# Channel tiles of a Mamba block's input projection taken in pairs by Strassen's product

**Trace summary.** How to read it: one execution, slowest core, us unless ns; L and a number is a source line. 1 busy time by engine, 2 the same in 40 slices (tenths; PEclk the granted TensorE clock), 3 DMA queues, 4 the chain that set the end, 5 groups by cost and what they waited for, 6 DMA issues and landing times.

```text
span 756.1 us, 12695 instructions; the slowest of 8 cores (749.3 to 756.1 us)
## 1 busy us (share of the span) xinstructions
PE 721.8 (95%) x3697; PEld 610.1 (81%) x3697; DVE 497.1 (66%) x614; ACT 507.1 (67%) x773; POOL 538.6 (71%) x397
## 2 busy tenths in 40 slices
PE   2989989999999999999999999999999999999986
PEld 2868778788888888888888888888888888888765
DVE  5588857675576667565666667565666667566576
ACT  4575558768756788568756787558755777577853
POOL 2566667658883898568873897668874897578983
PEclk9999999999999999999999999999999999999989
DMA  8324521312330243222330244122230244022342
GB/s 197 105 84 143 195 85 39 146 59 88 117 140 29 84 139 114 83 61 80 112 140 29 85 140 147 50 81 86 85 140 29 83 140 168 29 85 85 111 140 84
DMA packets 21091, 76.30 MB, mean 101 GB/s; under 512 B 2720, under 2 KB 3104, under 8 KB 20000
## 3 DMA queue, kind: packets, MB, share of 16 engines
q1 hardware_dynamic: 19728, 67.03, 27.1%
q10 hardware_dynamic: 1296, 8.45, 3.1%
HBM read 75.15 MB, written 0.33 MB: 100 GB/s over the span
## 4 chain that ended last, share of the span: by engine, by line
PE 83%; DVE 6%; issue 4%; ACT 3%; DMA 2%; POOL 1%; DVEq 0%; ACTq 0%; SPq 0%; POOLq 0%
PE proj L1059 47%; PE bank L1039 10%; PE bank L1120 10%; PE flip L1190 6%; PE bank L1128 3%; DVE u L921 2%; PE flip L1192 2%; DMA raw<-weights 1%; PE bank L1059 1%; PE proj L1161 1%; PE bank L1133 1%; DMA u<-x 1%; ACT w_hi L511 1%; POOL w_lo L429 1%; PE proj L1023 0%
## 5 line engine op out<-in xcount | busy, mean ns | idle before, releaser
L429 POOL TENSOR_TENSOR w_lo<-raw,w_hi 128x512 fp32r<-128x512 f32 x231 | 301.3, 1333 | 73.2 <-ACT w_hi L511 73.2
L921 DVE SCALAR_TENSOR_TENSOR u<-proj,cv,u 128x1021 f32<-128x1021 f32 (+2 forms) x216 | 276.5, 1280 | 79.3 <-ACT u L551 63.0
L473 POOL TENSOR_TENSOR xw_lo<-xw,xw_hi 128x896 fp32r<-128x896 f32 x62 | 132.0, 2130 | 87.9 <-ACT xw_hi L611 87.3
L1059 PE MATMUL proj<-xn_hi,w_lo 128*128 128x512 f32 x584 | 160.9, 397 | 5.9 <-DVE u L921 5.8
L511 ACT ACTIVATE w_hi<-raw 128x512 fp32r<-128x512 f32 x244 | 137.1, 622 | 39.8 <-DMA raw<-weights 39.6
L1059 PE MATMUL proj<-xn_lo,w_hi 128*128 128x512 f32 x584 | 157.1, 391 | 0.0
L1059 PE MATMUL proj<-xn_hi,w_hi 128*128 128x512 f32 x584 | 156.6, 390 | 0.0
L1059 PEld LDWEIGHTS proj<-xn_hi,w_lo 128*128 128x128 f32 x584 | 107.3, 189 | 27.8 <-issue 7.4
L1059 PEld LDWEIGHTS proj<-xn_lo,w_hi 128*128 128x128 f32 x584 | 110.2, 189 | 23.7
L1059 PEld LDWEIGHTS proj<-xn_hi,w_hi 128*128 128x128 f32 x584 | 109.6, 188 | 23.2
L714 ACT ACTIVATE u<-u 128x1024 f32<-128x1024 f32 x68 | 72.0, 1059 | 80.7 <-DVE u L921 80.4
(11 more groups left out here) (167 smaller groups left out, 861.1 us busy)
## 6 DMA issues: line engine op xcount, KB each, us to landing
raw<-weights SPq DMA_DIRECT2D x122, 512.0 KB, 3.7
cum_rows<-cum_rows_all ACTq DMA_DIRECT2D x8, 1024.0 KB, 7.0
u<-x SPq DMA_DIRECT2D x4, 256.0 KB, 4.5
th<-x SPq DMA_DIRECT2D x2, 256.0 KB, 7.1
x_dt<-x SPq DMA_DIRECT2D x2, 256.0 KB, 7.6
seg<-x SPq DMA_DIRECT2D x1, 256.0 KB, 3.6
out<-acc SPq DMA_DIRECT2D x1, 256.0 KB, 2.0
rows<-head_rows SPq DMA_DIRECT2D x1, 192.0 KB, 10.2
```

The costliest lines, as they stand in the source:

```text
L429: pool.tensor_tensor(w_lo[:, j % RING, :], raw[:, j % (2 * RAW_PAIRS), :], w_hi[:, j % RING, :].bitcast(F32), ALU.subtract).then_inc(lo_po ...
L473: pool.tensor_tensor(xw_lo[:, :, c:c + P], xw[:, t % 2, :].rearrange("p (z c) -> p z c", c=P), xw_hi[:, :, c:c + P].bitcast(F32), ALU.subt ...
L921: dve.scalar_tensor_tensor(out=u[n % 2][:, back:S], in0=proj[n % 2][:, 0:S - back], scalar=cv[:, 5 * n + j:5 * n + j + 1], in1=u[n % 2][:, ...
L1059: last = mm(d, a[:, k, :], v[:, k, cols], start=(j == 0 and k == 0), stop=(j == 2 and k == KT - 1))
```

**Starting point.**

| | us |
|---|---|
| time, median of 2 runs | 764.84 (757.04 to 772.65) |
| the profiled execution | 757.64 |
| its span, slowest core | 756.1 (cores 749.3 to 756.1) |
| PE busy | 721.8 (95%) |
| PEld busy | 610.1 (81%) |
| DVE busy | 497.1 (66%) |
| ACT busy | 507.1 (67%) |
| POOL busy | 538.6 (71%) |
| granted TensorE clock, mean | 0.992 |

**Reference program.**

```python
# S = 1024 rows, HID = 512, H = 128 heads of HP = 64, N = 128, G = 8 groups, INTER = 8192
xn = layernorm(x)
proj = einsum('bsd,ed->bse', xn, in_proj_w)      # gate | hBC | dt
hBC = silu(causal_conv4(hBC) + conv_b)           # 4 taps for each channel
Y_diag = einsum('bzlhn,bzshn,bhzls,bzshp->bzlhp', Cc, Bc, L, xch)     # own chunk of 128 rows
Y_off  = einsum('bzlhn,bzhpn,bhzl->bzlhp', Cc, prev, exp(A_cum))      # chunks before it
g = (Y + hs * D) * silu(gate)
s = (g * rsqrt(mean_group(g * g) + EPS) * norm_w) @ out_proj_w.T
ff = (silu(xn @ W_gate.T) * (xn @ W_up.T)) @ W_down.T
return x + s * silu(ff)
```

**Patch.** From tile 12 on, tiles are projected in pairs: the two tiles' weights and the two halves of the 1024 rows make 2x2 blocks (each block of weights covers 256 of the 512 inputs), and Strassen's product in Winograd's form computes them with seven block products of six matmuls each, where there were eight. The sums of the input blocks are built once, in slots 8 to 12, by VectorE and split by ScalarE and GpSimd. The sums of the weight blocks are built for each pair by VectorE (four of 128x256), and split too. Sums of products are kept in PSUM: ScalarE copies one half to the other tensor (the seed) and one to SBUF (`m5`), VectorE writes two half sums, and TensorE adds further products onto them. The opening slot has parts 0, 1 and 2 of the pair, the closing slot part 3. The PSUM tensor of the pair's first tile is the one that the tile before it used. To make room, several SBUF tensors share places, `cum_rows` has one buffer for two, and the hidden layer of the feed-forward part goes out to DRAM in slot 8 and comes back at the end. The core of the diff:

```diff
+FIRST_PAIR = 12
+LOAD_SUMS = 8
...
+def opens_pair(n):
+    return FIRST_PAIR <= n < TILES and n % 2 == 0
+def closes_pair(n):
+    return FIRST_PAIR <= n < TILES and n % 2 == 1
+def pair(n):
+    return (n - FIRST_PAIR) // 2
+def where(n):
+    if n < FIRST_PAIR:
+        return n % 2
+    return (n // 2 + 1) % 2 if n % 2 == 0 else n // 2 % 2
...
-    if s < TILES:
+    if s < TILES and not closes_pair(s):
         w.append(("in", s))
+    if opens_pair(s):
+        w.append(("in", s + 1))
...
+                if LOAD_SUMS < s <= LOAD_SUMS + 4:
+                    i = s - LOAD_SUMS - 1
+                    pool.wait_ge(t_hi_set, i + 1)
+                    pool.wait_ge(t_sum, (5, 9, 7, 9)[i])
+                    pool.tensor_tensor(t_lo[:, i, :, :], t_raw[:, i, :, :], t_hi[:, i, :, :].bitcast(F32),
+                                       ALU.subtract).then_inc(t_lo_set, 1)
+                if opens_pair(s + 1):
+                    p = pair(s + 1)
+                    for i, (lo, now, hi) in enumerate(((s_lo12, s12, s_hi12), (s_lo4, s4, s_hi4))):
+                        pool.wait_ge(s_sum, 4 * p + 4)
+                        pool.wait_ge(s_hi_set, 2 * p + i + 1)
+                        pool.tensor_tensor(lo, now, hi.bitcast(F32), ALU.subtract).then_inc(s_lo_set, 1)
...
+            def sums_high(n):
+                p = pair(n)
+                act.wait_ge(s_sum, 4 * p + 3)
+                act.activation(s_hi12, s12, ACT.Copy).then_inc(s_hi_set, 1)
+                act.wait_ge(s_sum, 4 * p + 4)
+                act.activation(s_hi4, s4, ACT.Copy).then_inc(s_hi_set, 1)
+            def seed(n):
+                act.wait_ge(pair_mm, 4 * pair(n) + 1)
+                act.wait_ge(taps, 3 * n)
+                act.activation(halves(proj[where(n)], 1), halves(proj[where(n + 1)], 1), ACT.Copy).then_inc(x_seed, 1)
+                act.wait_ge(pair_mm, 4 * pair(n) + 2)
+                passed(act, y_part, pair(n))
+                act.activation(m5, halves(proj[where(n + 1)], 0), ACT.Copy).then_inc(m5_set, 1)
...
+                if opens_pair(s):
+                    seed(s)
                 if 1 <= s <= TILES:
                     n = s - 1
...
+            def x_sums(s):
+                hi, lo = xn_blocks(xn_hi), xn_blocks(xn_lo)
+                t1, t2, t3, t4 = (t_raw[:, i, :, :] for i in range(4))
+                if s == LOAD_SUMS:
+                    sum_x(t1, f32(hi["k01 early"]), f32(hi["k01 late"]), ALU.subtract)
+                    sum_x(t1, t1, f32(lo["k01 early"]), ALU.add)
+                    sum_x(t1, t1, f32(lo["k01 late"]), ALU.subtract)
...
+            def weight_sums(n):
+                p, places = pair(n), []
+                for w in (("in", n), ("in", n + 1)):
+                    j = POS[w]
+                    dve.wait_ge(w_in[j // 2 % RAW_PAIRS], 16 * (j // 2 // RAW_PAIRS + 1))
+                    places.append(raw[:, j % (2 * RAW_PAIRS), :])
+                (a11, a12), (a21, a22) = ((t[:, 0:256], t[:, 256:512]) for t in places)
+                s1, s2 = s12[:, 0:256], s12[:, 256:512]
+                dve.wait_ge(proj_mm, n - 1 if p else n)
+                dve.tensor_tensor(s1, a21, a22, ALU.add).then_inc(s_sum, 1)
+                dve.wait_ge(s_sum, 4 * p + 1)
+                dve.tensor_tensor(a21, a11, a21, ALU.subtract).then_inc(s_sum, 1)
+                dve.tensor_tensor(s2, s1, a11, ALU.subtract).then_inc(s_sum, 1)
+                dve.wait_ge(s_sum, 4 * p + 3)
+                dve.tensor_tensor(s4, a12, s2, ALU.subtract).then_inc(s_sum, 1)
+            def first_half_sum(n):
+                x_buf, y_now = proj[where(n)], proj[where(n + 1)]
+                dve.wait_ge(m5_set, pair(n) + 1)
+                dve.wait_ge(pair_mm, 4 * pair(n) + 3)
+                dve.wait_ge(taps, 3 * n)
+                dve.tensor_tensor(halves(x_buf, 0), halves(y_now, 1), m5, ALU.add).then_inc(x_part, 1)
+            def second_half_sum(n):
+                y_now = proj[where(n + 1)]
+                dve.wait_ge(pair_mm, 4 * pair(n) + 4)
+                dve.tensor_tensor(halves(y_now, 0), halves(y_now, 1), m5, ALU.add).then_inc(y_part, 1)
...
+                if closes_pair(s):
+                    second_half_sum(s - 1)
                 for b in range(s in (1, 2), 2):
                     read_job(b, s)
+                if opens_pair(s + 1) and s + 1 > FIRST_PAIR:
+                    weight_sums(s + 1)
                 if 2 <= s <= TILES:
                     later_taps(s)
+                if s + 1 == FIRST_PAIR:
+                    weight_sums(s + 1)
+                if opens_pair(s):
+                    first_half_sum(s)
+                x_sums(s)
...
+            def pair_product(dst, w, v, start):
+                for j, (a, b) in enumerate(((w[1], v[0]), (w[0], v[1]), (w[0], v[0]))):
+                    for k in range(2):
+                        last = mm(dst, a[:, k * P:(k + 1) * P], b[:, k, :], start=(start and j == 0 and k == 0),
+                                  stop=(j == 2 and k == 1), skip_group_check=not start)
+                return last
+            def x_sum(i):
+                pe.wait_ge(t_lo_set, i + 1)
+                return t_hi[:, i, :, :], t_lo[:, i, :, :]
+            def pair_part(n, part_of_pair):
+                p = pair(n)
+                xs = {k: (a, xn_blocks(xn_lo)[k]) for k, a in xn_blocks(xn_hi).items()}
+                x0, x1 = halves(proj[where(n)], 1), halves(proj[where(n)], 0)
+                y0, y1 = halves(proj[where(n + 1)], 1), halves(proj[where(n + 1)], 0)
+                if part_of_pair == 0:
+                    a_hi, a_lo = weight_ready(("in", n))
+                    pe.wait_ge(taps, 3 * (n - 1))
+                    pair_product(y0, (a_hi[:, 0:256], a_lo[:, 0:256]), xs["k01 late"], True).then_inc(pair_mm, 1)
+                    pe.wait_ge(s_lo_set, 2 * p + 1)
+                    pair_product(y1, (s_hi12[:, 0:256], s_lo12[:, 0:256]), x_sum(0), True).then_inc(pair_mm, 1)
+                if part_of_pair == 1:
+                    a_hi, a_lo = weight_ready(("in", n))
+                    pe.wait_ge(x_seed, p + 1)
+                    pair_product(y0, (s_hi12[:, 256:512], s_lo12[:, 256:512]), x_sum(1), False).then_inc(pair_mm, 1)
+                    pair_product(x0, (a_hi[:, 256:512], a_lo[:, 256:512]), xs["k23 late"], False)
+                if part_of_pair == 2:
+                    pe.wait_ge(s_lo_set, 2 * p + 2)
+                    pe.wait_ge(x_part, p + 1)
+                    pair_product(x1, (s_hi4, s_lo4), xs["k23 early"], False).then_inc(proj_mm, 1)
+                    a_hi, a_lo = weight_ready(("in", n + 1))
+                    pair_product(y0, (a_hi[:, 0:256], a_lo[:, 0:256]), x_sum(2), False).then_inc(pair_mm, 1)
+                if part_of_pair == 3:
+                    a_hi, a_lo = weight_ready(("in", n + 1))
+                    pe.wait_ge(y_part, p + 1)
+                    pair_product(y0, (a_hi[:, 256:512], a_lo[:, 256:512]), x_sum(3), False).then_inc(proj_mm, 1)
...
             for s in range(SLOTS):
-                if s < TILES:
+                if opens_pair(s):
+                    pair_part(s, 0)
+                    pair_part(s, 1)
+                elif closes_pair(s):
+                    pair_part(s - 1, 3)
+                elif s < TILES:
...
                     last.then_inc(flip_mm, 1)
+                if opens_pair(s):
+                    pair_part(s, 2)
```

More of the change, by code:

```diff
@@ L180, in low_by_dve, with late_split @@
     return (j >= TAIL + 9 or w[0] in ("ffg", "ffu") and w[1] == 2 or w[:2] == ("gate", 1)) and j % 2 == 1
+def late_split(s, w):
+    return opens_pair(s) and POS[w] - RING >= POS[("in", s)]
 LOW_DVE = [sum(low_by_dve(i) for i in range(j + 1)) for j in range(len(STREAM))]
@@ L223, in build_program, with over @@
         u = [sb("u0", [P, S]), sb("u1", [P, S])]
-        th = sb("th", [P, S])
-        xw = sb("xw", [P, 2, OWN])
+        t_place = (nc.sbuf_base + 31) // 32 * 32
+        t_hi, t_lo = sb("t_hi", [P, 4, 2, 512], F32R), sb("t_lo", [P, 4, 2, 512], F32R)
+        def over(name, first, shape, dt=F32):
+            return nc.alloc_sbuf_tensor_at(name, shape, dt, offset=first)
+        ff_h, th, adt_flat, later, ones, cum_h, c_th = (
+            over(name, t_place + 4 * first, [P, n])[:, :] for name, first, n in (
+                ("ff_h", 0, FT * P), ("th", FT * P, S), ("adt", FT * P + S, S), ("later", 3456, P), ("ones", 3584, P),
+                ("cum_h", 3712, P), ("c_th", 3840, P)))
+        t_raw = over("t_raw", t_place + 4 * 4096, [P, 4, 2, 512])
+        y_end = over("y_end", t_place + 4 * 4096, [P, HC])[:, :]
+        s_hi12, s_hi4 = xn_hi[:, 0, 0:512], xn_hi[:, 1, 0:256]
+        s_lo12, s_lo4 = xn_lo[:, 0, 0:512], xn_hi[:, 1, 256:512]
+        s12 = over("s12", xn_place + 4 * KT * S, [P, 512])[:, :]
+        s4 = over("s4", xn_place + 4 * (S + 256), [P, 256])[:, :]
+        m5 = over("m5", xn_place + 4 * (KT * S + S), [P, 512])[:, :]
+        xw = sb("xw", [P, OWN])
```

(91 more changed lines are left out.)

58 lines of the change are left out of this document (31 added, 27 removed).

**Estimate beforehand.** TensorE, busy 80.00 of 80.00 us, was the bound; the change would make a waiting loop the limit, 4.4 us more for each of 30 pairs, about 130 us, or 123 with shorter waits: 880 us, 8 in 10 between 825 and 930.

**Effect.** Slower: a run takes 46.4% more time than it did.

| | before | after |
|---|---|---|
| time, median | 764.0 us (10 runs) | 1111.3 us (11 runs) |
| ratio to before | 1 | 1.464, 95% interval 1.459 to 1.470 |
| span of the profiled execution, slowest core | 756.1 us | 1110.7 us |
| matmuls; PE busy | 3697; 721.8 us (95%) | 3517; 816.7 us (74%) |

The account below looks back on a forecast made before the run.

Parts of the forecast that it names:

- the loop: From seed to seed through the taps of two tiles: 21 to 28 us, 23.4 on average, 4.4 us more a pair.
- the fewer matmuls: TensorE's projections: 42 matmuls for 48, saving 1.4 us a pair, 41 us over 30 pairs, if nothing waits.
- The seed closes a loop: A pair's second part waits for the seed, hence the previous tile's taps: 20.1 us before any job, against about 19.
- From seed to half sum: Second and third parts on TensorE: 12 matmuls 2.7 us, eight transposes 1.0, 12 matmuls 2.7; then half sum 0.8.
- From half sum to seed: Weight sums 1.5 us, three taps 4.04, SiLU and first tap 2.5, three taps 4.04, seed 0.75, plus the job's read.
- the SiLU and the first tap: Between two tiles' taps: 1.06 us and 1.19 us, with handovers 2.5 us.
- the four weight sums: On VectorE before the taps: four of 128x256, estimated at 1.5 us from 0.69 us at 128x512.
- the read of the job: VectorE or ScalarE reads the opening slot's job before the taps: 0.69 us, after TensorE's 5 us for a past product.
- three taps: Each tile's three taps, counted twice in the loop, at 4.04 us each time.
- the time outside the pairs: Before and after the 30 pairs: the forecast named no added cost there.
- The way to the other side: Taps ahead of TensorE in most pairs, seed ready, half of 41 us kept: 737 us; over 2% faster 0.05.

**Why the prediction was right about the loop and wrong about its length.**

**The main cause.** The changed kernel takes 1111 us for 764 (ratio 1.464) because its order ties TensorE to the taps of the tile just before: in 29 of 30 pairs it waits in the middle of a pair for a copy (the seed) that ScalarE can make only after those taps. The same kernel with the old order, which waits for the taps of the tile two before and leaves out the copies and half sums, takes 867 us. Without the sums of weight blocks as well it takes 785 us, where the kernel with the new order and without these sums takes 1035. So the order costs 244 to 260 us. The plainest proof is one wait: in a kernel that has only the fewer matmuls (three of the 24 left out in each tile from tile 12 on) and takes 721 us, one further wait a pair on TensorE, for the taps of the tile just before, gives 857 us, and no engine has more work. That one wait is about half of the order's cost. Added up in this order, in parts of the time before, the 0.464 is -0.047 for the fewer matmuls, 0.073 for the input sums and tighter buffers, 0.118 for the weight sums and their splits, and 0.320 for the order.

**Step by step.**

- *TensorE was the bound, and the fewer matmuls would save 41 us if nothing waited.* Right. With the fewer matmuls alone the kernel takes 720.6 us, 37 us less than before (ratio 0.953).
- *The seed closes a loop through the taps of two tiles that is longer than the 19 us of a pair.* Right. TensorE waited for the seed 156.3 us in 29 places, and a pair took 29.9 us (18.8 before).
- *The loop is 21 to 28 us, 23.4 us on average.* Wrong by 6.5 us a pair, and this is the step that failed: the loops measured 22 to 36 us. Over 28 pairs it is 182 us, most of the 231 us between forecast and result. Split at VectorE's second half sum, the forecast had 7.3 us from seed to half sum and 16.1 from there to the next seed; measured were 9.5 and 20.6.
  - *From seed to half sum, 2.2 us too little.* The forecast took 0.228 us for each matmul, from a kernel in which TensorE never stops. After most of the waits the clock is at its lower level of 1.2 GHz. In the window 511 to 516 us, after 9.5 us of idle time, the granted clock is 0.50, and two matmuls start every 0.85 us; from 517 on it is 1.00. The 12 matmuls behind the seed take 4.5 us on average and not 2.7. The Trainium skill, page "TensorE: Matmul & The Clock Gate", section "HAM oscillation — how this bites in real kernels", tells of a kernel that waits for its data at every tile and starts each tile at the lower clock. The trace agrees, with 0.50 after the wait. Giving TensorE 24 matmuls of other work in the wait brought the mean clock from 0.85 to 0.91 and left the time at 1110.5 us; in 17 of 30 pairs that work ran on after the seed was there. So the clock lengthens the loop, but is not the reason for it.
  - *From half sum to seed, 4.5 us too little.* The largest miss is the time from the end of one tile's taps to the start of the next tile's, with the SiLU and the first tap between: forecast 2.5 us, measured 5.9 on average. ScalarE does more there. In 11 of 29 loops it stands at a weight copy until its DMA has landed, 1.8 us a loop on average; table loads take 0.6 us and exponentials 0.6 us. In these 11 loops the first tap starts 8.0 us after the taps, in the other 18 it starts 2.3 us after. The second miss is the four weight sums: forecast 1.5 us, measured 3.3 from their start to the taps. They are busy 2.7 us on average, and single ones take 2.2 us where alone they take 0.42, as a GpSimd instruction runs at that moment. The half sum with the read of the job was taken as 4.1 us on average and took 3.1, and three taps take 4.05 us for 4.04. The weight sums and their splits together cost 77 us in the new order.
- *Nothing was added for the time outside the pairs.* Too little: the first tap of tile 12 comes at 180.9 us and not at 157.1, 24 us later. Without the weight sums it comes at 171.2, so some 14 us are the input sums in slots 8 to 12 and the tighter buffers, and 10 the first pair's weight sums. 18 us more follow until tile 14 (39.7 us between the two, 21.3 before).
- *The way to the other side: the taps run ahead, 737 us.* It happened in only one of 30 pairs. What it asks for is the old order, and even there the change's added work gives 867 us.

The sum closes: 24 us up to tile 12, 18 to tile 14, 28 x 11.08 = 310 in the pairs to tile 70, and 2 at the end are 354 us. The spans (1110.7 and 756.1) differ by 354.6.

**What stays open.** The new order costs about twice what its one wait costs; the copies, the half sums and the waits between them were not taken apart. The clock is at most a part: some 2 us a pair between seed and half sum, and no run shows what a kernel without that loss takes. Nor is it known which of the tighter buffers makes the pair 1.4 us longer in the old order without weight sums (18.99 us, and 17.63 with only the fewer matmuls); ScalarE's waits for weight DMAs are 67.9 us there, and 34.9 with only the fewer matmuls.

**What to carry to other kernels.**

A change that saves work on a full engine is judged first by its waits: list for each part what it waits for, and where the producer runs in order, add up everything that stands ahead of it. A dependency on the step just before, where there used to be one step of slack, cost 4.4 us a pair by itself here, against 1.2 us saved by the fewer matmuls. Where an engine in the loop also copies what DMAs bring, its waits for them are part of the loop: here 1.8 us a pair. Once the full engine idles, its own instructions are priced at the clock that it has after idling, and an operation moved to another engine at what it takes beside that engine's neighbours.

**What the runs showed of the hardware.**

- After a wait of 9.5 us matmuls of 128x512 ran at granted clock 0.50 for the 5 us that followed: two started every 0.85 us, and every 0.46 us at clock 1.00. The kernel after had 180 matmuls fewer and TensorE was busy 95 us longer.
- A VectorE sum of 128x256 with both inputs in SBUF took 0.42 us alone and 2.21 us beside a GpSimd subtraction of 128x896. In the kernel after, 23 of the 120 such sums took over 0.6 us, and each ended 0.28 us after a GpSimd instruction did.
- 720 further matmuls, put where TensorE waits in a loop that other engines set, added nothing to the time (1110.5 us for 1111.3).
